# DLRM tower on one core: one picked table instead of two, products in rows of 27, bounded weight loads

## What was changed

Only feature 2 is picked by one-hot products; feature 7 is gathered as well, so a tile has 26 gathers in chunks of 4, 4, 4, 4, 4, 3, 3. The picked table is filled up with zeros on the host to 1024 rows and loaded on 128 partitions. `prod32` and ScalarE's compaction go: VectorE's transpose writes rows of 27 directly. A weight load waits until the weights four loads earlier have been copied, the table is loaded after weight pair 7, and the ids of tile 0 come in a load of their own. At the start, splitting weights comes behind the embeddings of each chunk; in the last tile the rows of the last two chunks are multiplied between and behind the bursts of products.

```diff
-PICKED = [2, 7]
+PICKED = [2]
-SIZES = [4, 4, 4, 4, 3, 3, 3]
+SIZES = [4, 4, 4, 4, 4, 3, 3]
-TABLE_AFTER = [3, 5]
+TABLE_AFTER = [7]
+W_AHEAD = 4
...
     if tile.t == 0:
-        return [(0, g) for g in (2 * q - 2, 2 * q - 1) if 0 <= g < HOTS]
-    if tile.parity == 0:
-        return [(tile.pair, NQ - 1 + q)] if q < HOTS - NQ + 1 else []
-    return [(tile.pair + 1, q)] if q < NQ - 1 and tile.t + 1 < TILES else []
+        return {3: [(0, 0)], 4: [(0, 1)], 5: [(0, 2), (0, 3)]}.get(q, [])
+    return [(tile.pair + 1, q - 1)] if tile.parity == 1 and 1 <= q <= HOTS and tile.t + 1 < TILES else []
...
-        prod32 = sb("prod32", [P, FEATURES, BLOCK32])
-        h1 = prod32[:, :H1 // BLOCK32, :].rearrange("p g s -> p (g s)")
-        prod = sb("prod", [P, FEATURES * FEATURES])
+        prod = sb("prod", [P, BLOCK32 * FEATURES])
+        h1 = prod[:, :H1]
...
             def load_weights(j):
+                if j >= W_AHEAD:
+                    sp.wait_ge(w_hi_ready, j - W_AHEAD + 1)
...
-                sp.dma_start(table_raw[k][:, :, :], picked_tables[k].rearrange("(p b) d -> p b d", b=ROW_BLOCKS)
+                sp.dma_start(table_raw[k][:, :, :], picked_tables[k].rearrange("p (b d) -> p b d", b=ROW_BLOCKS)
...
-            sp.dma_start(ids_sb[:, :], ids[:, :]).then_inc(ids_loaded, 16)
+            sp.dma_start(ids_sb[:, :GATHERS], ids[:, :GATHERS]).then_inc(first_ids_loaded, 16)
+            sp.dma_start(ids_sb[:, GATHERS:], ids[:, GATHERS:]).then_inc(ids_loaded, 16)
...
-            def compact_products(prev, n):
-                act.wait_ge(prod32_ready, prev.t + 1)
-                if n >= 2:
-                    act.wait_ge(extra_ready, prev.t * 3)
-                nc.scalar.copy(prod[:, :].rearrange("p (g f) -> p g f", f=FEATURES),
-                               prod32[:, :, 0:FEATURES]).then_inc(prod_ready, 1)
...
+                if n == 0:
+                    split_weights(0)
+                    split_weights(1)
                 for q in range(NQ):
-                    if n == 0:
-                        for j in weights_in(q):
-                            split_weights(j)
-                        if 1 <= q <= len(PICKED):
-                            split_table(q - 1)
...
                     if tile is not None:
                         embedding_hi(tile, q, n)
+                        if picks_taken_after(tile, q):
+                            pick_halves_hi(tile.pair)
+                    if n == 0:
+                        for j in weights_after(q):
+                            split_weights(j)
+                        if q == 2:
+                            split_table(0)
...
             def products_by_sample(prev, n):
                 dve.wait_ge(gram_ready, prev.t + 1)
-                nc.vector.transpose(prod32[:, :, :],
-                                    gram[:, :, 0:FEATURES].rearrange("p s g -> p g s")).then_inc(prod32_ready, 1)
+                nc.vector.transpose(prod[:, :].rearrange("p (f g) -> p g f", g=FEATURES),
+                                    gram[:, :, 0:FEATURES].rearrange("p s g -> p g s")).then_inc(prod_ready, 1)
...
                     products(prev, n, 0)
                     products(prev, n, 1)
-                    multiply_rows(prev, NQ - 1, n - 1)
+                    multiply_rows(prev, NQ - 2, n - 1)
                     products(prev, n, 2)
                     products(prev, n, 3)
+                    multiply_rows(prev, NQ - 1, n - 1)
                     multiply_picks(prev, n)
...
+def on_partitions(table):
+    table = np.asarray(table)
+    rows = np.zeros((P * ROW_BLOCKS, DIM), table.dtype)
+    rows[:len(table)] = table
+    return rows.reshape(P, ROW_BLOCKS * DIM)
```

More of the change, by code:

```diff
@@ L32 @@
 NQ = len(CHUNKS)
-ROWS = 1000
 ROW_BLOCKS = 8
-K_ROWS = ROWS // ROW_BLOCKS
 HOT_BLOCKS = 2
@@ L95, in over_unrolled, with weights_after, picks_taken_after @@
     body(None, tile_of(TILES - 1), TILES)
-def weights_in(q):
-    return range(4) if q == 0 else range(2 * q + 2, min(2 * q + 4, W_PAIRS))
+def weights_after(q):
+    return range(2 * q + 2, min(2 * q + 4, W_PAIRS))
 def hots_in(tile, q):
     if tile.t == 0:
-        return [(0, g) for g in (2 * q - 2, 2 * q - 1) if 0 <= g < HOTS]
-    if tile.parity == 0:
-        return [(tile.pair, NQ - 1 + q)] if q < HOTS - NQ + 1 else []
-    return [(tile.pair + 1, q)] if q < NQ - 1 and tile.t + 1 < TILES else []
-def picks_taken_at(tile):
-    return 5 if tile.t == 0 else 3
+        return {3: [(0, 0)], 4: [(0, 1)], 5: [(0, 2), (0, 3)]}.get(q, [])
+    return [(tile.pair + 1, q - 1)] if tile.parity == 1 and 1 <= q <= HOTS and tile.t + 1 < TILES else []
+def picks_taken_after(tile, q):
+    return tile.parity == 0 and q == (NQ - 1 if tile.t == 0 else 1)
 def build(nc, ids, pick_ids, dense, tables, picked_tables, weights, b2, w3, out):
@@ L148, in build @@
         emb_lo = [sb(f"emb_lo{b}", [P, CHUNK * P], F32R) for b in range(2)]
-        table_hi = [sb(f"table_hi{k}", [K_ROWS, ROW_BLOCKS, DIM], F32R) for k in range(len(PICKED))]
+        table_hi = [sb(f"table_hi{k}", [P, ROW_BLOCKS, DIM], F32R) for k in range(len(PICKED))]
         table_raw, table_lo = [], []
@@ L154, in build @@
             sb(f"table_area{k}", [P, ROW_BLOCKS * DIM + align // 4])
[L155 to L159, removed]
+            table_raw.append(nc.alloc_sbuf_tensor_at(f"table_raw{k}", [P, ROW_BLOCKS, DIM], F32, offset=at))
+            table_lo.append(nc.alloc_sbuf_tensor_at(f"table_lo{k}", [P, ROW_BLOCKS, DIM], F32R, offset=at))
+        row_number = sb("row_number", [P, ROW_BLOCKS])
+        pick_ids_sb = [sb(f"pick_ids_sb{k}", [P, PAIR], I32) for k in range(len(PICKED))]
+        hot = [sb(f"hot{b}", [P, HOT_BLOCKS, PAIR], F32R) for b in range(2)]
         pick_hi = sb("pick_hi", [P, len(PICKED) * PAIR], F32R)
         pick_lo = sb("pick_lo", [P, len(PICKED) * PAIR], F32R)
-        prod32 = sb("prod32", [P, FEATURES, BLOCK32])
-        h1 = prod32[:, :H1 // BLOCK32, :].rearrange("p g s -> p (g s)")
-        prod = sb("prod", [P, FEATURES * FEATURES])
+        prod = sb("prod", [P, BLOCK32 * FEATURES])
+        h1 = prod[:, :H1]
         extra = sb("extra", [P, EXTRAS])
@@ L176, in build @@
         misc = pb("misc")
-        picks = pb("picks")
+        picks = pb("picks")[:, :len(PICKED) * PAIR]
         gram_banks = gram[:, :, :].rearrange("p (b s) g -> p b (s g)", b=2)
@@ L183, in build @@
         small_loaded = sem("small_loaded")
+        first_ids_loaded = sem("first_ids_loaded")
         ids_loaded = sem("ids_loaded")
@@ L212, in build @@
         gram_ready = sem("gram_ready")
-        prod32_ready = sem("prod32_ready")
         prod_ready = sem("prod_ready")
@@ L235, in load_pick_ids @@
                     sp.wait_ge(hot_ready, ((pair - 1) * HOTS + (k + 1) * TABLE_HOTS) * HOT_BLOCKS)
-                sp.dma_start(pick_ids_sb[k][:, :], pick_ids[pair, k].partition_broadcast(K_ROWS)
+                sp.dma_start(pick_ids_sb[k][:, :], pick_ids[pair, k].partition_broadcast(P)
                              ).then_inc(pick_ids_loaded[k], 16)
             def load_weights(j):
+                if j >= W_AHEAD:
+                    sp.wait_ge(w_hi_ready, j - W_AHEAD + 1)
                 sp.dma_start(w_raw[:, 2 * j:2 * j + 2, :], weights[j].rearrange("p (k n) -> p k n", k=2)
@@ L279, in step @@
                 if n == 0:
+                    pool.wait_ge(first_ids_loaded, 16)
+                elif n == 1:
                     pool.wait_ge(ids_loaded, 16)
@@ L315, in pick_halves_hi @@
                     act.wait_ge(pick_multiplied, 2 * pair)
-                nc.scalar.copy(pick_hi[:, :], picks[:, :]).then_inc(pick_hi_ready, 1)
+                nc.scalar.copy(pick_hi[:, :], picks).then_inc(pick_hi_ready, 1)
             def embedding_hi(tile, q, n):
@@ L320, in embedding_hi @@
                 b = tile.bank(q)
-                act.wait_ge(transposed, tile.chunks(q))
+                if q < NQ - 1:
+                    act.wait_ge(transposed, tile.chunks(q))
+                else:
+                    act.wait_ge(raw_ready, tile.chunks(q))
                 if n >= 1 or q >= 2:
@@ L356, in step @@
             def step(tile, prev, n):
-                before = {1: compact_products, 2: extras_hi, 3: relu1, 4: h1_hi}
+                before = {2: extras_hi, 3: relu1, 4: h1_hi}
+                if n == 0:
+                    split_weights(0)
+                    split_weights(1)
                 for q in range(NQ):
-                    if n == 0:
-                        for j in weights_in(q):
-                            split_weights(j)
-                        if 1 <= q <= len(PICKED):
-                            split_table(q - 1)
                     if prev is not None and q in before:
                         before[q](prev, n)
-                    if tile is not None and tile.parity == 0 and q == picks_taken_at(tile):
-                        pick_halves_hi(tile.pair)
                     if tile is not None:
```

(48 more changed lines are left out.)

## The computation

```python
e = jnp.stack([tbl_0[ids[:, 0]], ..., tbl_26[ids[:, 26]]], axis=1)     # 2048 x 27 x 128
inter = jnp.einsum('bfd,bgd->bfg', e, e)[:, _TRIU_I, _TRIU_J]          # 2048 x 351
h = jnp.concatenate([e.reshape(B, -1), inter, dense_ctx], axis=1)      # 2048 x 3823
h = jnp.maximum(h @ W_top1 + b_top1, 0.0)                              # 3823 x 512
h = jnp.maximum(h @ W_top2 + b_top2, 0.0)                              # 512 x 256
y = h @ W_top3                                                         # 256 x 1
```

## The kernel as it stood

| | before |
|---|---|
| time, median of three (range) | 571.52 us (570.17 to 571.77) |
| the profiled execution, its time / span | 571.3 / 569.5 us |
| mean granted TensorE clock | 0.979 |
| TensorE busy | 523.1 us (92%) |
| VectorE busy | 255.0 us (45%) |
| ScalarE busy | 133.8 us (23%) |
| GpSimd busy | 381.1 us (67%), of it 400 gathers 380.3 us |
| chain that ended last | PE 84%, DMA 5%, DVE 4%, ACT 3% |

### One profiled run, no edit

How to read it: one execution, slowest core, us unless ns; L and a number is a source line. 1 busy time by engine, 2 the same in 40 slices (tenths; PEclk the granted TensorE clock), 3 DMA queues, 4 the chain that set the end, 5 groups by cost and what they waited for, 6 DMA issues and landing times.

```text
span 569.5 us, 14822 instructions
## 1 busy us (share of the span) xinstructions
PE 523.1 (92%) x6496; PEld 427.6 (75%) x6496; DVE 255.0 (45%) x557; ACT 133.8 (23%) x235; POOL 381.1 (67%) x407
## 2 busy tenths in 40 slices
PE   0548699999999999999999999999999999999995
PEld 0336578787888878787888878787787878887884
DVE  3447554442534454352634454352634444252532
ACT  6466321120202221120212221121212221030211
POOL 5777547677776777677776777677677777677000
PEclk9978799999999999999999999999999999999998
DMA  8983212122222222122212222122222221122000
GB/s 263 261 287 109 53 29 61 48 65 53 61 57 57 52 56 63 48 61 57 62 52 57 52 58 61 48 64 55 56 53 62 56 54 53 50 54 52 12 1 2
DMA packets 18227, 39.24 MB, mean 69 GB/s; under 512 B 6954, under 2 KB 9466, under 8 KB 18164
## 3 DMA queue, kind: packets, MB, share of 16 engines
q0 software_dynamic: 12800, 26.24, 17.9%
q1 hardware_dynamic: 5364, 12.07, 6.8%
HBM read 38.27 MB, written 0.01 MB: 67 GB/s over the span
## 4 chain that ended last, share of the span: by engine, by line
PE 84%; DMA 5%; DVE 4%; ACT 3%; issue 2%; SPq 1%; DVEq 0%; ACTq 0%
PE acc L547 21%; PE acc L551 19%; PE acc L548 19%; PE gram L614 7%; PE trans L543 7%; DMA w_raw<-weights 5%; PE picks L566 3%; PE picks L567 2%; DVE emb_lo L441 2%; PE misc L547 1%; PE misc L551 1%; PE misc L548 1%; PE misc L652 1%; ACT emb_hi L325 1%; PE misc L630 1%
## 5 line engine op out<-in xcount | busy, mean ns | idle before, releaser
L288 POOL DMA_INDIRECT rows<-table,ids_sb x400 | 380.3, 951 | 145.6 <-issue 114.2
L547 PE MATMUL acc<-w_hi,emb_hi 128*128 128x512 f32 x400 | 172.2, 431 | 17.3 <-DVE emb_lo L441 17.1
L548 PE MATMUL acc<-w_lo,emb_hi 128*128 128x512 f32 x400 | 161.9, 405 | 0.0
L551 PE MATMUL acc<-w_hi,emb_lo 128*128 128x512 f32 x400 | 161.8, 405 | 0.0
L441 DVE TENSOR_TENSOR emb_lo<-trans,emb_hi 128x512 fp32r<-128x512 f32 (+1 forms) x112 | 70.2, 627 | 164.9 <-ACT emb_hi L325 164.9
L325 ACT CAST emb_hi<-trans 128x512 fp32r<-128x512 f32 (+1 forms) x112 | 60.6, 541 | 232.4 <-PE trans L543 232.4
L547 PEld LDWEIGHTS acc<-w_hi,emb_hi 128*128 128x128 f32 x400 | 77.6, 194 | 35.3 <-issue 21.0
L551 PEld LDWEIGHTS acc<-w_hi,emb_lo 128*128 128x128 f32 x400 | 77.8, 194 | 18.9
L548 PEld LDWEIGHTS acc<-w_lo,emb_hi 128*128 128x128 f32 x400 | 78.2, 195 | 13.9
L543 PE MATMUL trans<-ident,rows 128*128 128x128 f32 x400 | 64.6, 280 | 18.5 <-DMA rows<-table,ids_sb 18.5
L432 DVE COPY embT<-trans 128x512 f32<-128x512 f32 (+1 forms) x112 | 69.6, 622 | 0.0
(11 more groups left out here) (55 smaller groups left out, 402.9 us busy)
## 6 DMA issues: line engine op xcount, KB each, us to landing
w_raw<-weights SPq DMA_DIRECT2D x16, 512.0 KB, 20.5
rows<-table,ids_sb POOLq DMA_INDIRECT x400, 2.5
pick_ids_sb<-pick_ids SPq DMA_DIRECT2D x16, 125.0 KB
table_raw<-table SPq DMA_DIRECT2D x2, 500.0 KB
ids_sb<-ids SPq DMA_DIRECT2D x1, 200.0 KB, 2.6
b_sb<-b SPq DMA_DIRECT2D x1, 128.0 KB, 10.7
w_sb<-w SPq DMA_DIRECT2D x1, 128.0 KB, 15.1
dense_sb<-dense SPq DMA_DIRECT2D x1, 128.0 KB, 14.5
```

The lines of the kernel that those rows point to most:

```text
L288: nc.gpsimd.indirect_dma_start(rows[:, f, :], None, tables[f], bass.IndirectOffsetOnAxis(ap=ids_sb[:, tile.t * GATHERS + f:tile.t * GATHER ...
L547: nc.tensor.matmul(into, hi, weight_hi, start=first, stop=False)
L548: nc.tensor.matmul(into, hi, weight_lo, start=False, stop=False)
L551: return nc.tensor.matmul(into, lo, weight_hi, start=False, stop=final)
```

## A guess before measuring

GpSimd was to become the limit at 32.5 us a tile: 526 us to the end of gathers, then the tail, 550 us of span, 552 us of time; with 1.5 us for a remaining stop 553.5 us, between 548 and 562 us.

## On the chip

Faster: a run takes 3.7% less time than it did.

The changed kernel takes 549.56 us (median of four runs, 548.50 to 551.49) against 571.64 us for the kernel before on the same chips: a ratio of 0.9625, 95% interval 0.9602 to 0.9648. That is 22.1 us less.

A forecast was written before the change was run, and what follows sets the result against it.

The forecast's parts named there:

- The direction: Whole kernel: faster by over 0.3% with chance 0.92, within 0.3% 0.03, slower 0.05.
- the work taken off TensorE: Each tile: 15.4 us of one-hot matmuls a pair go, 16 transposes come; 0.9 us less a tile, to 31.3 us.
- GpSimd as the new limit: Each tile: 26 gathers at 1.25 us make 32.5 us, above TensorE's 31.3 us, so GpSimd sets the pace.
- the earlier start: Start: at most four ordered weight loads and one table less let tile 1 begin early, removing GpSimd's 9.18 us stop.
- tile 1 in time for GpSimd: Start: tile 1 begins before GpSimd has filled the buffer, near 69 us, so that GpSimd never stops.
- The sum: Whole kernel: 4.26 + 416 x 1.25 + about 2 us = 526 us, then the tail: 550 us span, 552 us time.
- a stop that might stay: GpSimd's early stop: if some stays, up to 6 us come on top; 1.5 us were allowed for it.
- long gathers: GpSimd's gathers: about 2 us added to 416 x 1.25 us for gathers that take longer.
- the tail: After the last gather: rows some 2 us, transposes 0.5 us, then 21.5 us as before to the span's end.
- The compaction: Tail, after the last transposes: dropping ScalarE's compaction there saves 0.8 us.
- the deferred chunk: Tail: the deferred chunk costs about as much as the 0.8 us that dropping the compaction saves.

## Afterwards

### Why the prediction was right, and which step of it was not

The prediction was 553.5 us, between 548 and 562 us, with a chance of 0.92 for faster; 549.56 us were measured. The direction, the work taken off TensorE and GpSimd as the new limit were right. The causes that it gave for the earlier start, the larger part of the gain, were not the main one.

**The main cause of the measured gain** is a start that is 14.6 us earlier, and of the start it is that the picked tables, and the ids broadcast for them, no longer lie on 125 partitions. Put alone into the kernel before, with both of its tables kept, that one edit (tables filled up to 1024 rows, on 128 partitions) took it from 571.34 to 556.69 us, a ratio of 0.9732 (0.9711 to 0.9753), 14.7 us. While the loads on 125 partitions were under way, the DMA engines were busy for 92% and more of the time and moved 252 and 257 GB/s from 10 to 30 us; with 128 partitions they moved 379 and 388. The weights behind them landed sooner: ScalarE, which splits them, had waited 10.6 us for them between 18 and 34 us, and no longer does. TensorE began tile 0's products at 53.9 us instead of 68.0 us, with tiles as long as before.

**The parts don't add up, and the padding is not needed for this result.** With the table put back on 125 partitions and everything else changed, tile 0's products began at 60.3 us, 7.0 us later than in the changed kernel but still 7.6 us earlier than in the kernel before, and the kernel took 550.55 us, which the spread of the runs can't tell from 549.56 us. So either way to an earlier start is enough: the partitions are worth 14.7 us in the kernel before and nothing clear of noise in the changed one, where GpSimd's pace hides them. That half of the start was not taken apart: one table less (two loads on 125 partitions instead of four), the bound on the weight loads and the new order are all in it.

The Trainium skill ("DMA: Bandwidth & Descriptors", section "Why a DMA increments its semaphore by 16 and not by 1") says that a transfer is split over the largest number of engines, up to 16, that divides the outer dimension of both sides; by that rule 128 partitions use 16 engines, 125 partitions 5. The traces agree in number: beside its data, each load on 128 partitions left 16 packets of 4 bytes in the trace, and each on 125 partitions 5. The load of each single engine was not read, so it stays open how five of them can slow the whole queue.

**The step that failed: why the start gets shorter.** The prediction put it down to weight loads that are bounded to four and ordered, and to one table less. With the bound alone taken away the changed kernel took 549.37 us and began tile 0's products at 54.0 us, against 53.4 us. With the old loads, the old order of splitting and the old place of the one-hot matrices put back as well, it took 548.81 us and began them at 49.3 us: with the table on 128 partitions the new order is over 4 us later than the old one, not earlier. One table less may help the start, but by less than the partitions: with the old order and 128 partitions the products began at 53.9 us with two tables and at 49.3 us with one, and the two kernels differ by more than the table. What the prediction needed, tile 1 in time for GpSimd, came true all the same (60.2 us, where it had said 69 us), so this half of its number was right with some luck. The profile before could have warned: from 30 to 40 us its DMA engines moved 329 GB/s at a busy share of 0.98, and from 20 to 30 us 257 GB/s at 1.02. How many loads are under way was not the only thing that made them slow, and the change from 125 to 128 partitions was in the diff.

**The work taken off TensorE** was right. The prediction counted 15.4 us of one-hot matmuls against 1.6 us of transposes and so expected 0.9 us less a tile, from 32.2 to 31.3 us. From the first products of tile 1 to those of tile 11 a tile took 32.18 us before and 31.33 us after, 0.85 us less. That 32.2 us had been read from the distance of gathers did no harm, since there GpSimd was waiting for TensorE.

**GpSimd as the new limit** was right as a mechanism, and put too early. The prediction let 26 gathers at 1.25 us, 32.5 us a tile, set the pace throughout. In fact TensorE transposed the first rows of tile 1 at 60.2 us, when GpSimd had gathered all but the last seven features of that tile; it then gained 1.2 us a tile on GpSimd (32.5 - 31.33), and waited for rows for the first time behind 400 us. With 15 gathers left out of the kernel (the rows of tile 0 used again for that feature), GpSimd's pace was 31.2 us a tile and the kernel took 544.92 us: the limit costs 4.6 us. One way of adding up, then, in measured times: 571.3 to 556.7 us by the partitions, to 544.9 us by the rest of the change without GpSimd's limit, most of it the shorter tile, and back to 549.6 us with the limit. It is also why a start that is 7.0 us later costs so little: the gathers, which start at 3.4 us and never stop, decide the end in one case and TensorE in the other, and their first products of tile 15 lie within 2 us of each other.

**The sum** of the prediction had 526 us for the last gather and 24 us from there to the end of the span, 550 us, and 1.5 us for a stop that might stay. Measured: the last gather ends at 524.1 us, the span at 546.6 us, 22.5 us later, and there was no stop. The 3.4 us less of span are 0.9 us of an earlier first gather, 1.3 us of long gathers that didn't come and 1.5 us in the tail, less 0.3 us by which the sum was rounded down. The tail's part is no merit of the kernel: it was sized on an execution in which the granted clock was 0.57 in the last layers, and in the one measured it was 1.00, which makes up 1.2 us. The 1.5 us set aside weren't needed either.

**The compaction** was expected to save 0.8 us in the tail, and the deferred chunk to cost as much. ScalarE's 0.80 us are gone, but VectorE's transpose, which now writes the rows of 27 itself, takes 1.93 us instead of 1.08 us there. From the first products of tile 15 to the first transpose of the products' matrix the changed kernel takes 7.9 us (528.16 to 536.02 us), the kernel before 7.5 us (550.06 to 557.57 us): the two cancel within 0.4 us, as forecast.

### What to carry to other kernels

Where a start waits for loads, look at what the DMA engines move and not only at how busy they are. Here a busy share near 1 at 250 GB/s, where the same chip moved 390 with other shapes, came from loads on 125 partitions that slowed the loads queued with them; filling up to 128 costs a few rows of zeros. It is a hint and not a proof: with all loads on 128 partitions and at most four weight loads under way, the changed kernel too moved only 248 GB/s at a share of 0.86 from 30 to 40 us. Put the suspected part alone into the kernel before, and take it alone out of the changed one: the two can differ (14.7 us and about 1 us here), and only both together say what it is worth. And when two engines pace a kernel within a few per cent (here 31.3 and 32.5 us a tile), neither's start nor the other's saving can be added up: follow both to the end and see which one arrives last, and from when on. Compare tiles over the same stretch in both kernels, since the last ones are shorter (30.2 us for the last step before, 32.2 us for the mean).

### What the runs showed of the hardware that had not been expected

- With loads of 500 KB and 125 KB on 125 partitions, all DMA moved less while they were under way: 252 to 257 GB/s instead of 379 to 388 GB/s from 10 to 30 us, at a busy share of 0.92 and more in both. Whether the tables or the broadcast ids do it was not tried apart.
- VectorE's transpose of 128 x 864 f32 out of PSUM took 1.07 us when its result was written in rows of 32, and 1.93 us when it was written with a stride into rows of 27.
- The pace of indirect gathers of 128 rows, one in 1.25 us, hardly depended on what else DMA moved: in the kernel with the old start two gathers of those from 20 to 30 us took 1.52 and 0.98 us, at 391 GB/s, and the others there 0.94 or 0.95 us, as in the middle of the kernel at 56 GB/s.
- In the last layers the granted clock was 0.57 in three of the eight profiled executions and 1.00 in the others; where it was 0.57, from the first products of tile 15 to the end of the span took 19.4 to 19.5 us, and 18.3 to 18.8 us elsewhere.
